# A six-layer perceiver block: expert weighings issued earlier on VectorE, and the end of the cross attention reordered

**Profiler page.** One profiled execution on the slowest core, in us unless ns is written; L12 is line 12 of the kernel. 1 busy time (PEld: TensorE's weight loads), 2 busy tenths in 40 slices (PEclk: granted clock), 3 DMA queues, 4 the chain that ended last, 5 costly groups with the idle time before them and its releaser, 6 DMA issues.

```text
span 219.0 us, 5202 instructions
## 1 busy us (share of the span) xinstructions
PE 207.9 (95%) x1680; PEld 141.3 (65%) x1680; DVE 166.8 (76%) x385; ACT 152.1 (69%) x684; POOL 112.3 (51%) x168
## 2 busy tenths in 40 slices
PE   7999999999999899999999999999998899999795
PEld 6569962674886465556655566655645569678595
DVE  3385866569469989999999999999985376563583
ACT  2256167529589999999999999999991156264220
POOL 4770038101558689989898777887772250100000
PEclk9999999999999999999999999999999999999999
DMA  5945018915911344496978323330000000018600
GB/s 133 337 114 115 11 53 249 238 44 165 289 30 24 94 124 110 110 224 155 214 155 239 95 78 99 97 97 3 1 4 0 0 3 3 0 35 219 138 0 24
DMA packets 38488, 22.58 MB, mean 103 GB/s; under 512 B 4889, under 2 KB 37310, under 8 KB 38334
## 3 DMA queue, kind: packets, MB, share of 16 engines
q1 hardware_dynamic: 38318, 22.20, 39.1%
q10 hardware_dynamic: 144, 0.07, 0.1%
HBM read 17.63 MB, written 4.36 MB: 100 GB/s over the span
## 4 chain that ended last, share of the span: by engine, by line
PE 46%; POOL 31%; issue 10%; ACT 8%; DMA 2%; DVE 2%; POOLq 0%; SPq 0%; DVEq 0%; ACTq 0%
POOL half L523 15%; POOL quart L530 9%; POOL vs L516 5%; PE PS L1459 3%; PE PS L1450 3%; PE PS L1113 3%; PE PS L1078 3%; PE PS L1451 3%; PE PS L1045 3%; PE PS L1212 3%; ACT arena L692 2%; PE PS L1056 2%; DMA cx<-in_ctx_dram 2%; PE PS L1065 2%; PE PS L1387 2%
## 5 line engine op out<-in xcount | busy, mean ns | idle before, releaser
L914 DVE TENSOR_REDUCE mD<-PS 128x4 fp32r<-128x512 f32 x128 | 82.9, 672 | 3.9 <-PE PS L1302 2.3
L692 ACT ACTIVATE arena<-PS 128x128 f32<-128x128 f32 x256 | 78.2, 460 | 0.0
L692 ACT ACTIVATION_READ_ACCUMULATOR arena<-PS 128x1 f32 x256 | 73.8, 394 | 0.0
L1302 PE MATMUL PS<-qst,kst 128*128 128x512 f32 x128 | 55.3, 434 | 1.6 <-ACT arena L692 1.0
L683 ACT ACTIVATE arena<-PS 128x512 f32<-128x512 f32 x64 | 49.1, 767 | 0.0
L523 POOL TENSOR_TENSOR half<-arena 128x512 f32<-128x512 f32 x31 | 39.7, 1281 | 13.9 <-ACT arena L683 13.6
L1309 PE MATMUL PS<-mD,minus_r 128*128 128x512 f32 x128 | 43.6, 380 | 0.0
L1302 PEld LDWEIGHTS PS<-qst,kst 128*128 128x128 f32 x128 | 23.9, 187 | 24.0 <-issue 9.9
L1321 PE MATMUL PS<-arena,vs 128*32 128x256 f32 x512 | 34.3, 385 | 0.8 <-POOL vs L516 0.8
L433 POOL TENSOR_TENSOR rstd<-mv,mhalf 128x1 f32<-128x1 f32 x12 | 6.6, 554 | 38.8 <-DVE mv L758 38.5
L1309 PEld LDWEIGHTS PS<-mD,minus_r 128*128 128x128 f32 x128 | 24.0, 188 | 3.5 <-DVE mD L914 0.8
(11 more groups left out here) (212 smaller groups left out, 338.2 us busy)
## 6 DMA issues: line engine op xcount, KB each, us to landing
kst<-kscr SPq DMA_DIRECT2D x64, 128.0 KB, 2.8
kscr<-khi SPq DMA_DIRECT2D x8, 256.0 KB, 3.2
kscr<-arena SPq DMA_DIRECT2D x8, 256.0 KB, 3.5
big<-wscr SPq DMA_DIRECT2D x2, 640.0 KB, 8.6
cx<-in_ctx_dram SPq DMA_DIRECT2D x4, 256.0 KB, 4.8
cx<-in_ctx_dram SPq DMA_DIRECT2D x1, 1024.0 KB, 8.1
big<-wscr SPq DMA_DIRECT2D x2, 256.0 KB, 4.0
wxq<-in_L_xattn_Wq_dram SPq DMA_DIRECT2D x4, 64.0 KB, 4.2
```

The costliest lines, as they stand in the source:

```text
L692: last = nc.scalar.activation(ex[:, t % TSLOTS, k % G, h, :], PS[:, k % SBANKS, T * h:T * h + T], ACT.Exp, scale=SCALE, accum_out=z[:, t % ...
L914: v.tensor_reduce(mD[:, k % MSLOTS, :], PS[:, k % SBANKS, :].rearrange("p (h t) -> p h t", h=GH), AX.X, ALU.max).then_inc(d_max_ready, 1)
L1302: mm(PS[:, k % SBANKS, :], kst[:, t // 2 % KPAIRS, G * (t % 2) + g, :], qst[:, t // NT, g, :, :].rearrange("p h t -> p (h t)"), start=True ...
```

**Timings so far.**

- time, median of 3: 220.74 us (220.55 to 220.8)
- profiled execution: 220.74 us, its span 219.0 us
- busy: PE, VectorE, ScalarE, GpSimd: 95%, 76%, 69%, 51% of the span
- granted TensorE clock: full in every slice
- the cross attention's loop: ScalarE has no idle time in 68 to 162 us
- last exponentials end: 164.83 us
- layer norm statistics of batch 1 begin after the projection: 169.99 us
- `down(1)`, `down(2)`, `down(3)`, `down(4)` begin: 204.50, 205.92, 207.49, 208.91 us
- the last eleven `down` run without a gap: from 211.53 us, 5.07 us
- DMA of the rows to weigh by: engines busy until about 207 us

**Task.**

```python
# layer 4: N=2, L=128 queries, S=2048 keys, H=16 heads of width 8
sm = jnp.einsum('nlhd,nshd->nlhs', q, k) / math.sqrt(D)
sm = jax.nn.softmax(sm, axis=1)                       # over the queries
attn = jnp.einsum('nlhs,nshd->nlhd', sm, v).reshape(N, L, H * D)
x = x + attn @ Wo + bo
...
# layer 6: 256 rows, 32 experts of inner width 64, the top 8 weighed
shared = jnp.dot(silu(jnp.dot(x, Wg_s) + bg_s) * (jnp.dot(x, Wu_s) + bu_s), Wd_s) + bd_s
gate = silu(jnp.einsum('th,ehi->eti', x, Wg) + bg[:, None, :])
up = jnp.einsum('th,ehi->eti', x, Wu) + bu[:, None, :]
down = jnp.einsum('eti,eih->eth', gate * up, Wd) + bd[:, None, :]
routed = jnp.einsum('te,eth->th', w_full, down)
x = x + shared + routed
```

**Patch.** In the experts, weighings 1 and 2 come after gate 9 in place of gate 11, and those that follow stand between the gates 10 to 16. In the cross attention, batch 0's heads are masked in the loop (at tile 18) into a buffer of their own, and projected before the last three applies; batch 1 is applied into two banks, one for each half of the heads, and masked and projected by halves. VectorE's first sum of the last tile comes ahead of the sums of the tile before.

```diff
-X_BANKS = {2: (2, 3), 3: (2, 3), 4: (6, 4), 5: (3, 7)}
+X_BANKS = {2: (2, 3), 3: (2, 3), 4: (2, 3), 5: (3, 7)}
...
+        heads_masked = [vm[:, 0, :, :].rearrange("p h r -> p (h r)").rearrange("p (h t) -> p h t", h=GH), otmp[:, :, :]]
+        def heads_bank(b, part):
+            return 7 - part if b else 6
...
-            def heads_out(b):
-                dve.wait_ge(d_applied, (b + 1) * NT)
-                if b == 1:
-                    dve.wait_ge(proj_psum_ready, 2 * B + 1)
-                v.tensor_tensor(otmp[:, :, :], PS[:, 6 + b, :].rearrange("p (h t) -> p h t", h=GH),
-                                mask4[:, :, None].broadcast_to([128, GH, T]), ALU.mult).then_inc(d_heads_masked, 1)
+            def heads_out(b, heads):
+                bank = heads_bank(b, heads.start // 2)
+                v.tensor_tensor(heads_masked[b][:, heads, :], PS[:, bank, :].rearrange("p (h t) -> p h t", h=GH)[:, heads, :],
+                                mask4[:, heads, None].broadcast_to([128, heads.stop - heads.start, T]),
+                                ALU.mult).then_inc(d_heads_masked, 1)
...
+                if t == NT + ALAG - 1:
+                    dve.wait_ge(d_applied, NT)
+                    heads_out(0, slice(0, GH))
-            heads_out(0)
+            last_sums(TILES - 1, 0)
             sums(TILES - 2)
             sums_reciprocal(TILES - 2)
-            last_sums(TILES - 1)
+            last_sums(TILES - 1, 1).then_inc(d_sums_ready, 1)
             sums_reciprocal(TILES - 1)
             residual_variance(4, 0)
-            heads_out(1)
+            dve.wait_ge(d_half_applied, 1)
+            heads_out(1, slice(0, 2))
+            dve.wait_ge(d_applied, TILES)
+            heads_out(1, slice(2, 4))
...
-            for n in range(FAHEAD + 1):
+            for n in range(FAHEAD - 1):
                 gated(n)
             weighed(1)
             weighed(2)
-            for n in range(FAHEAD + 1, CH + 1):
+            gated(FAHEAD - 1)
+            weighed(3)
+            weighed(4)
+            gated(FAHEAD)
+            weighed(5)
+            weighed(6)
+            gated(FAHEAD + 1)
+            gated(FAHEAD + 2)
+            weighed(7)
+            weighed(8)
+            for n in range(FAHEAD + 3, CH + 1):
                 gated(n)
-                for k in (2 * (n - FAHEAD) + 1, 2 * (n - FAHEAD) + 2):
+                for k in (2 * (n - FAHEAD) + 3, 2 * (n - FAHEAD) + 4):
                     weighed(k)
...
# apply(t) on PE
+                if t == NT:
+                    pe.wait_ge(d_heads_masked, 1)
...
+                    if t == TILES - 1 and part == 0:
+                        last.then_inc(d_half_applied, 1)
# project_heads(b) on PE
-                pe.wait_ge(d_heads_masked, b + 1)
-                if b == 0:
-                    residual(4, 0)
                 for h in range(GH):
+                    pe.wait_ge(d_heads_masked, 1 if b == 0 else h // 2 + 2)
...
-            for t in range(TILES - ALAG, TILES - 1):
+            pe.wait_ge(d_exp_ready, UNITS - 2)
+            residual(4, 0)
+            project_heads(0)
+            for t in range(TILES - ALAG, TILES):
                 apply(t)
-            project_heads(0)
-            apply(TILES - 1)
+            pe.wait_ge(d_exp_sums_ready, UNITS - 2)
             residual(4, 1)
             project_heads(1)
```

More of the change, by code:

```diff
@@ L53 @@
 K_DVE = 2
-XNT_BANKS = [(6, 7), (0, 7), (0, 7), (2, 7), (2, 1)]
-X_BANKS = {2: (2, 3), 3: (2, 3), 4: (6, 4), 5: (3, 7)}
+XNT_BANKS = [(6, 7), (0, 7), (0, 7), (4, 7), (2, 1)]
+X_BANKS = {2: (2, 3), 3: (2, 3), 4: (2, 3), 5: (3, 7)}
 V_BG, V_BU, V_Q0, V_K0, V_XK, V_Q1, V_K1, V_GS, V_US, V_XQ = 0, 16, 32, 33, 34, 35, 36, 37, 38, 39
@@ L278, in perceiver @@
         d_applied = sem("d_applied")
+        d_half_applied = sem("d_half_applied")
         d_heads_masked = sem("d_heads_masked")
@@ L919, in sums, with last_sums @@
                 v.tensor_reduce(z[:, t % TSLOTS, 0:G:2, :], quart[:, t % TSLOTS, :, :, :], AX.X, ALU.add).then_inc(d_sums_ready, 1)
[L921 to L925, removed]
+            def last_sums(t, n):
+                dve.wait_ge(d_exp_ready, 2 * t + n + 1)
+                return v.tensor_reduce(z[:, t % TSLOTS, 2 * n, :], ex[:, t % TSLOTS, 2 * n, :, :], AX.X, ALU.add)
             def sums_reciprocal(t):
@@ L1022, in _ @@
             weighed(2)
-            for n in range(FAHEAD + 1, CH + 1):
+            gated(FAHEAD - 1)
[9 more added lines that the diff above has]
+            for n in range(FAHEAD + 3, CH + 1):
                 gated(n)
-                for k in (2 * (n - FAHEAD) + 1, 2 * (n - FAHEAD) + 2):
+                for k in (2 * (n - FAHEAD) + 3, 2 * (n - FAHEAD) + 4):
                     weighed(k)
-            for k in range(2 * (CH - FAHEAD) + 3, CH + 1):
+            for k in range(2 * (CH - FAHEAD) + 5, CH + 1):
                 weighed(k)
@@ L1318, in apply @@
                     pe.wait_ge(v_rows_ready, CHUNKS)
+                if t == NT:
+                    pe.wait_ge(d_heads_masked, 1)
                 for part in range(2):
                     for g in range(G):
-                        last = mm(PS[32 * g:32 * g + 32, 6 + t // NT, 2 * T * part:2 * T * part + 2 * T], vs[:, t % TSLOTS, g, :],
+                        last = mm(PS[32 * g:32 * g + 32, heads_bank(t // NT, part), 2 * T * part:2 * T * part + 2 * T],
+                                  vs[:, t % TSLOTS, g, :],
                                   ex[:, t % TSLOTS, g, 2 * part:2 * part + 2, :].rearrange("p h t -> p (h t)"),
-                                  start=(t % NT == 0 and part == 0), stop=(t % NT == NT - 1), skip_group_check=True)
+                                  start=(t == 0 and part == 0) or t == NT, stop=(t % NT == NT - 1), skip_group_check=True)
+                    if t == TILES - 1 and part == 0:
+                        last.then_inc(d_half_applied, 1)
                 last.then_inc(d_applied, 1)
             def project_heads(b):
-                pe.wait_ge(d_heads_masked, b + 1)
-                if b == 0:
-                    residual(4, 0)
                 for h in range(GH):
-                    last = mm(PS[:, X_BANKS[4][b], 0:D], otmp[:, h, :], wxo[:, :], start=False, stop=(h == GH - 1),
+                    pe.wait_ge(d_heads_masked, 1 if b == 0 else h // 2 + 2)
+                    last = mm(PS[:, X_BANKS[4][b], 0:D], heads_masked[b][:, h, :], wxo[:, :], start=False, stop=(h == GH - 1),
                               skip_group_check=True)
```

**Effect.** Change in run time: -1.5%.

The changed kernel took 217.19 us (median, 216.78 to 217.68) beside 220.64 us (220.15 to 220.8) for the kernel before: ratio 0.9847, 95% interval 0.9831 to 0.9863, about 3.4 us less. Its profiled execution took 216.78 us, with a span of 215.0 us.

A forecast was written before the change was run, and what follows sets the result against it. The prediction took PE's waits for VectorE's program order to bound two stretches, the experts and the end of cross attention: 220.74 - 2.0 - 2.1 + 0.1, about 216.8 us, range 216.1 to 217.9.

The forecast's parts named there:

- Experts, forecast 2.0 us: Expert stretch: with the first weighing behind gate 9, the last eleven downs begin near 209.5, not 211.53: 2.0 us less.
- Weighing 7 waits for its rows, and it is hidden: Experts: weighing 7 comes at about 206.8, its rows near 207, its down is due only near 210; wait hidden.
- Last apply 1.26 us earlier: End of cross attention: apply starts near 165.65, not 166.91, with batch 0 out of the way and last reciprocal 0.35 earlier.
- Masking and projecting by halves, forecast 0.8 to 0.9 us: End of cross attention: about half of mask (0.69 us) and projection (1.16 us) stays behind the apply, saving 0.8 to 0.9.
- The mask in the loop, forecast 0.1 us: Attention loop: batch 0's mask, about 0.65 us, costs 0.1 us, given scores ready early and 0.1 us regained per tile.

**Why the forecast of a gain of 3.9 us was right in direction and half a microsecond too large.**

The main cause of the result: two stretches lost waits that came of a fixed order of work. In the experts PE no longer waits for weighings that VectorE did behind two more gates, worth 2.06 us. At the end of the cross attention batch 0's projection no longer stands ahead of the last apply on PE, and batch 1's mask and projection start behind half of what they needed before, worth 1.85 us together. The mask of batch 0, moved into the attention loop, takes 0.49 us back. The sum, 3.42 us, is what was measured (220.64 to 217.19 us, ratio 0.9847, interval 0.9831 to 0.9863), and it lies in the forecast range of 216.1 to 217.9 us.

- **Experts, forecast 2.0 us: right.** The first weighing stood behind gates 10 and 11, and PE idled 1.42 us before the first weighted down projection. Behind gate 9 it is done in time, and the downs then follow each other by 1.31 us with nothing in between. With this order alone the kernel took 218.77 us beside 220.46, and its expert stretch was 2.06 us shorter.
- **Weighing 7 waits for its rows, and it is hidden: right.** VectorE waited 1.6 us for the load in the changed kernel, and 0.2 us with the new order alone; the expert stretch was 24.06 us long in both.
- **Last apply 1.26 us earlier: right.** Against the start of the last whole-block exponential it began 1.19 us earlier: 3.96 us behind it before, 2.77 after. By the traces 0.29 of that is that the last scaled values were ready sooner, as VectorE had summed one block of the last tile earlier (0.35 was forecast), and 0.90 that PE was free when they came. The two weren't run apart.
- **Masking and projecting by halves, forecast 0.8 to 0.9 us: mis-sized.** From the last apply to the statistics it took 3.08 us before and 2.42 after, 0.66 less. With the first mask held back until both halves of the apply were done, and all else as in the changed kernel, it took 2.81 us. So the mask's early start gives 0.39 us and the projection behind the first mask 0.27. Half of each was too much to expect: two masks took 0.86 us where one took 0.69, and the projection still ran its full 1.06 us behind the residual. Putting the residual ahead of the last apply didn't help: it shortened this part by 0.04 us, but the apply began later, and the stretch from the last exponential to the statistics grew by 0.25 us.
- **The mask in the loop, forecast 0.1 us: this step failed.** I took a delay of 0.65 us, subtracted scores that stand ready half a microsecond or more before ScalarE reads them, and 0.1 us regained in each tile. The delay of VectorE's maxima was 0.90 us: 0.61 of the mask and most of the rest a wait for the apply of tile 15, which VectorE reached too soon. The lead of half a microsecond is there for the first two blocks of a tile (0.87 and 0.90 us), but not for the third, whose exponential begins 0.04 us behind its subtraction in every tile of the kernel before from 4 to 30. The delay got there through PE, which had no gap in its rows around the mask (busy 12.00 of 12 us): its subtractions came 0.47, 0.62 and 0.65 us late, one block after another, and the exponential behind the last of these 0.65. So only about 0.25 of the 0.90 us was absorbed, and 0.17 us came back in all and not 0.1 in each tile; how it came back isn't shown. The mask moved into the loop alone made the kernel slower: 221.03 us beside 220.46, ratio 1.0021 (1.0007 to 1.0035), its loop 0.47 us longer, all of it from that one delay. In four pieces, two tiles apart, it cost the loop 0.10 us: pieces of about 0.2 us delayed no exponential, except the first, which waited for the same apply. VectorE's share of busy time, 11.55 of 12 us, told neither.

The Trainium skill, "PSUM — Partial Sum Buffer", section "Engine vs sequencer instructions", says that the queues of VectorE, ScalarE and GpSimd are strictly first in, first out. The traces agree: maxima that would have begun 0.16 us behind the reciprocal began 1.06 us behind it, after the mask's wait and its run, and weighings stood behind gates in the kernel before.

Left open: a whole mask one tile later, where its apply is long done, wasn't tried. By the slack and the return measured here, 0.61 - 0.25 - 0.17, I estimate 0.2 us for it in place of 0.49. Nor was it tried to leave the mask behind the loop, where VectorE had taken it at 162.06 us in the kernel before, and to project batch 0 then, where PE waited 0.84 us ahead of the last apply but one; batch 1's halves would then need a bank of their own.

**What to carry to other kernels.**

In a loop in which the engines hand on to each other without gaps, work added to one of them costs the part of its single delay, the wait for its own input included, that the next hand-overs don't absorb, and in this loop little came back. Don't judge the slack from one hand-over: here two blocks of a tile had 0.9 us in hand and the third had none. So place the work where its input is long done, and cut it into pieces shorter than the slack. At the end of a stage, look for the engine that waits behind a fixed order, and move the piece it waits for to just behind the last thing that piece needs; but what fills a wait is free, and moved ahead of the critical step it is not.

**What the runs showed of the hardware that was not expected.**

The landing of the first context load moved the whole span: 3.92 us in one profiled execution and 4.54 in another, on the chain from the start, and 3.93 and 4.58 us in two executions of kernels whose code is the same up to the end of the cross attention. That 0.6 us is more than the loop's loss and as large as the whole scatter of the kernel before (220.15 to 220.8 us), so effects of half a microsecond are told apart here by stretches of the trace: the loop took 95.37 and 95.36 us in two kernels that leave it alone, and 95.84 to 95.86 us in all five with the mask moved into it whole.
